# Softmax sums from pairs of key blocks, projections ahead of scores, and gate mixing in pieces

## The chip, the cores and the metric

The kernel runs on one core of a Trainium2 chip. The metric is the device time of one execution in microseconds, of which the median of several runs is taken. The engines are TensorE (PE, its weight loads PEld), VectorE (DVE), ScalarE (ACT), GpSimd (POOL) and SyncE (SP, which here issues DMAs).

## The reference

Four graph layers run one behind the other on x (4096 x 128, f32) with one adjacency matrix (4096 x 4096, about 5 entries a row). Each adds its result to x and normalizes over the features: a GCN with a nearest-neighbour graph, a transformer convolution, a convolution of two hops, and a framelet layer. The change lies in the second:

```python
q = (x @ Wq + bq).reshape(n, H, C)          # n = 4096, H = 4 heads, C = 32
k = (x @ Wk + bk).reshape(n, H, C)
v = (x @ Wv + bv).reshape(n, H, C)
attn = jnp.einsum('nhc,mhc->hnm', q, k) / sqrt(C)
neg = where(adj == 0.0, -inf, attn)
e = where(adj == 0.0, 0.0, exp(neg - max(neg, axis=-1)))
denom = jnp.sum(e, axis=-1, keepdims=True)
out = jnp.einsum('hnm,mhc->nhc', e / denom, v)
x_r = x @ Ws + bs
beta = sigmoid(concatenate([out, x_r, out - x_r]) @ Wb)
x = layernorm(x + beta * x_r + (1 - beta) * out)
```

## The kernel before

Rows are worked on in blocks of 128 (NB = 32 of them) and in chunks of 512 (NCH = 8 of them, BPC = 4 blocks each). The order of work is written out by hand in five instruction streams, one per engine, which meet at counting semaphores. Each engine takes its stream in order: an instruction that waits holds up all behind it on its engine.

**Projections** (`turn_kx`, `values`, `key_query` on TensorE, `halve` on ScalarE, `stack` on VectorE). For each chunk j there are eight projections (keys and queries of four heads). `key_query(j, i)` writes one of three PSUM banks, `halve` makes the low f16 half of it, VectorE adds both (L1443) into the keys kst or the queries. Some scores of query chunk 0 are interleaved: `first_units(j)` gives none for j = 0, eight for j = 1 to 3, 24 for j = 4 to 6 and 16 for j = 7, so one, three or two a projection. On TensorE's stream each projection is followed by its share of scores (L872 to L875).

**Scores and their maxima.** A row maximum is needed before the exponentials of a query chunk. `score` (L843) writes 128 queries x 512 keys of one head into one of two PSUM banks in turn (the ring: `ring_slot` waits until the use before last has been taken, `ring_free`), and VectorE's `take_score` (L1467) adds the mask and takes the maximum. A query block has 32 scores (4 heads x 8 key chunks). Masks are bf16 rows made from adjacency rows by `make_mask_part` (L1458), four parts a block, each behind a score with i % 8 == 3 (scores 3, 11, 19, 27) of the query block before. Block 0 of a chunk gets its mask at the start of the chunk. The adjacency rows (2 MB a block) come by SP into two buffers in turn, `adj_rows` and `maskb`; `next_rows(b)` waits until mask b - 2 is complete. `find_shift` and `place_shift` put the maxima into the queries.

**The attention loop** (L936 to L951) goes over query chunks c and key blocks kb, with g = 32 c + kb. In an iteration TensorE does: up to five scores of the next query chunk (PACE = 5, from kb = LEAD = 3 on; chunk 7 has none), in places two, one and two around the two `masked_scores` halves (each eight matmuls, L905 and L909); then `weigh_values(g - 1)`, the f32 products of the exponentials with V into bank 6 (L927) and with a matrix of ones into bank 7 (L931), 32 columns for each head. ScalarE's `exponentials` (L1103) fill one of two pairs of buffers in `work`, and wait until the block before last has been weighed.

**The end of a chunk.** ScalarE copies banks 6 and 7 (`copy_out`), TensorE transposes them in iteration kb = 1 of the next chunk (`turn_out`, L891), VectorE divides and forms the input of the gate (`take_out`, L1492 to L1508), ScalarE takes its exponential, and VectorE's `blend` (L1516 to L1527: two small operations, four with gate and output, one add to xres, four bn_stats, four bn_aggr) mixes and takes the statistics, as one piece behind score 15 of query block 0. In the last chunk VectorE normalizes chunks 0 to 6 and splits them into f16 halves in `maskb` (`finish`, L1530) for the product that follows the loop (L647 to L649).

## Time and profile before

| what | us |
|---|---|
| median of 3 runs | 3207.82 (3202.60 to 3212.86) |
| the profiled execution | 3193.62 |
| its span | 3191.8 |
| projections, 1060 to 1253.5 | 193.5 |
| attention loop, from 1253.5 to the next product at 2490.7 | 1237.2 |

Over the span TensorE is busy for 2834.4 us (89%), VectorE for 1904.2 (60%), ScalarE for 987.3 (31%), POOL for 150.2 (5%). Matmul ends are modelled and matmuls overlap, so the distance between starts says more than a busy time. A row of the timeline gives the start, the time that the instructions merged in it take, engine, line and operation, and in brackets how long the engine had been idle before it and what ended that. The table by stage gives for each engine the busy time and the number of instructions; PEclk is the granted TensorE clock as a share of 2.4 GHz. The other level is 1.2 GHz, 0.5.

### The profile page before, as it was taken

To read this page: it belongs to the slowest core of one execution; us is meant where nothing else is said; L and a number is where in the kernel's file an instruction comes from. 1 tells how busy PE (TensorE), PEld (TensorE's weight loads), DVE (VectorE), ACT (ScalarE), POOL (GpSimd) and SP (SyncE) were. 2 spreads that over 40 slices of the span, in tenths; PEclk is the share of its full clock that TensorE was granted. 3 is DMA by queue.
4 is the path that set the end of the run, shared out by engine and by line. 5 is a ranking of instruction groups with operands and counts; after the bars stand their busy time and mean duration, and the time that the engine had idled before them with its cause. 6 is when DMAs were issued, how large, how long until landed. Compare 5 with 4: busy or idle time off the path is not lost.

```text
span 3191.8 us, 43185 instructions
## 1 busy us (share of the span) xinstructions
PE 2834.4 (89%) x16669; PEld 1376.8 (43%) x16669; DVE 1904.2 (60%) x3872; ACT 987.3 (31%) x1143; POOL 150.2 (5%) x218
## 2 busy tenths in 40 slices
PE   5566897999699656999999999999999999999998
PEld 4445443222244322444444444444445444444444
DVE  7899636999735777757575757575742232540022
ACT  3344302444100322444444444444456101110000
POOL 2000000000176100000000000000000000000000
PEclk7788999999899798999999999999999999999999
DMA  9899992000498411111111111111020797979897
GB/s 347 320 385 389 384 391 89 0 0 0 165 401 347 159 57 43 54 64 54 64 53 64 54 63 54 63 54 63 31 83 1 294 391 304 389 308 386 321 389 296
DMA packets 69219, 588.40 MB, mean 184 GB/s; under 512 B 7456, under 2 KB 15648, under 8 KB 38992
## 3 DMA queue, kind: packets, MB, share of 16 engines
q1 hardware_dynamic: 51200, 505.43, 40.1%
q10 hardware_dynamic: 12944, 71.31, 5.9%
q0 software_dynamic: 4928, 9.61, 1.0%
q8 instruction: 103, 1.69, 0.2%
q14 instruction: 44, 0.36, 0.0%
HBM read 509.78 MB, written 76.55 MB: 184 GB/s over the span
## 4 chain that ended last, share of the span: by engine, by line
PE 65%; DVE 12%; issue 11%; DMA 6%; POOL 3%; ACT 2%; DVEq 0%; POOLq 0%; ACTq 0%
PE PS L647 8%; PE PS L649 8%; PE PS L648 8%; PE PS L927 8%; PE PS L931 7%; PE PS L843 6%; PE PS L905 6%; PE PS L909 6%; DMA adjT_tiles<-tiles 5%; DVE near L1467 5%; POOL adj_rows L610 3%; PE PS L640 2%; PE PS L831 1%; DVE tiles L1458 1%; PE PS L716 1%
## 5 line engine op out<-in xcount | busy, mean ns | idle before, releaser
L1467 DVE CUSTOM_DVE_ANT_0 near<-PS,tiles 128x512 bf16<-128x512 f32 x1024 | 671.0, 688 | 236.9 <-PE PS L843 235.4
L1103 ACT ACTIVATE work<-PS,zero 128x1024 f32<-128x1024 f32 x512 | 558.3, 1114 | 653.5 <-PE PS L909 652.6
L843 PE MATMUL PS<-R,qst 128*128 128x512 f16 x1024 | 347.1, 389 | 95.1 <-DVE rs_part L1467 93.4
L647 PE MATMUL PS<-tiles,XA 128*128 128x512 f16 x976 | 375.2, 384 | 36.5 <-issue 26.4
L905 PE MATMUL PS<-qst,R 128*128 128x256 f16 x2048 | 393.6, 274 | 2.1 <-DVE qst L1485 1.3
L909 PE MATMUL PS<-identb,tiles 128*128 128x256 bf16 x2048 | 392.3, 273 | 0.0
L648 PE MATMUL PS<-tiles,XA 128*128 128x512 f16 x976 | 374.6, 384 | 0.0
L649 PE MATMUL PS<-tiles,XA 128*128 128x512 f16 x976 | 373.9, 383 | 0.0
L640 PE MATMUL PS<-ident,tiles 128*128 128x128 f32 x1024 | 175.9, 339 | 127.6 <-DVE tiles L1157 109.8
L927 PE MATMUL PS<-work,XA 128*32 128x512 f32 x2048 | 275.9, 611 | 0.0
L931 PE MATMUL PS<-work,ones 128*32 128x512 f32 x2048 | 271.1, 601 | 0.0
L905 PEld LDWEIGHTS PS<-qst,R 128*128 128x128 f16 x2048 | 195.0, 98 | 136.5 <-ACT work L1103 56.1
L843 PEld LDWEIGHTS PS<-R,qst 128*128 128x128 f16 x1024 | 85.4, 97 | 350.9 <-DVE rs_part L1467 266.7
L640 PEld LDWEIGHTS PS<-ident,tiles 128*128 128x128 f32 x1024 | 152.6, 177 | 150.5 <-DVE tiles L1157 132.1
L909 PEld LDWEIGHTS PS<-identb,tiles 128*128 128x128 bf16 x2048 | 201.2, 98 | 24.1
L981 ACT ACTIVATE tiles<-PS 128x512 f16<-128x512 f32 x256 | 141.5, 600 | 177.5 <-DMA adjT_tiles<-tiles 102.3
L1013 ACT ACTIVATE work<-PS 128x512 f32<-128x512 f32 x48 | 28.6, 596 | 508.4 <-PE PS L649 457.6
L1157 DVE SCALAR_TENSOR_TENSOR tiles<-PS,tiles 128x512 f16<-128x512 f32 x256 | 163.1, 686 | 37.2 <-ACT tiles L981 36.3
L1050 ACT ACTIVATE tiles<-PS 128x1024 f32<-128x1024 f32 x128 | 123.1, 1027 | 172.1 <-DVE idx L1389 138.0
L647 PE MATMUL PS<-tiles,maskb 128*128 128x512 f16 x464 | 175.9, 379 | 0.0
L648 PE MATMUL PS<-tiles,maskb 128*128 128x512 f16 x464 | 175.9, 379 | 0.0
L649 PE MATMUL PS<-tiles,maskb 128*128 128x512 f16 x464 | 175.9, 379 | 0.0
(219 smaller groups left out, 2947.9 us busy)
## 6 DMA issues: line engine op xcount, KB each, us to landing
tiles<-adjT_tiles SPq DMA_DIRECT2D x168, 2048.0 KB, 9.6
tiles<-in_adj_dram SPq DMA_DIRECT2D x32, 2048.0 KB, 10.3
adjT_tiles<-tiles ACTq DMA_DIRECT2D x32, 2048.0 KB, 7.6
adj_rows<-in_adj_dram SPq DMA_DIRECT2D x16, 2048.0 KB, 8.3
maskb<-in_adj_dram SPq DMA_DIRECT2D x16, 2048.0 KB, 8.4
R<-adjT_tiles SPq DMA_DIRECT2D x2, 2048.0 KB, 10.3
query_chunks<-work SPq DMA_DIRECT2D x6, 512.0 KB, 2.6
qst<-query_chunks SPq DMA_DIRECT2D x6, 512.0 KB, 3.3
```

The source lines that it names most:

```text
L640: ins = pe.transpose(bank(c % TURN)[:, b * P:(b + 1) * P], src, ident[:, :])
L647: pe.matmul(y, x_hi, t_hi, start=start, stop=False, skip_group_check=True)
L648: pe.matmul(y, x_hi, t_lo, start=False, stop=False, skip_group_check=True)
L649: return pe.matmul(y, x_lo, t_hi, start=False, stop=stop, skip_group_check=True)
L843: pe.matmul(ring_slot("score", c, qb, h, t), qst[:, q % 2, h, qb * P:(qb + 1) * P], kst[:, h, t * CH:(t + 1) * CH], start=True, stop=True) ...
L905: pe.matmul(dst[:, i * 2 * P:(i + 1) * 2 * P], kst[:, h, kb * P:(kb + 1) * P], qst[:, c % 2, h, half * 2 * P:(half + 1) * 2 * P], start=(i ...
L909: ins = pe.matmul(dst.rearrange("p (h b q) -> p b h q", h=2, b=2)[:, i, :, :], masks[:, c % 2, 2 * half + i, kb * P:(kb + 1) * P], identb[ ...
L927: pe.matmul(head_rows(6, h), V[:, kb * F + C * h:kb * F + C * (h + 1)], weights_of(g, h), start=(kb == 0), stop=(kb == NB - 1), skip_group ...
L931: ins = pe.matmul(head_rows(7, h), ones32[:, :], weights_of(g, h), start=(kb == 0), stop=(kb == NB - 1), skip_group_check=True, tile_posit ...
L1103: act.activation(expo[:, 2 * (g % 2) + pr, :], PS[:, (2 + 2 * pr) * CH:(4 + 2 * pr) * CH], ACT.Exp, bias=zero1[:, :], scale=ATT_SCALE / SP ...
L1157: dve.scalar_tensor_tensor(tiles16[:, 2 + q % 2, 1, c, :], bank(c % 4), SPLIT, tiles16[:, 2 + q % 2, 0, c, :], ALU.mult, ALU.subtract)\
L1467: dve.tensor_tensor_reduce(out=junk[:, n % 2, :], in0=bank(n % 2), in1=mask_of(b)[:, t * CH:(t + 1) * CH], scale=1.0, scalar=-3.0e38, op0= ...
```

## The change

It has these parts.

- **Pairs.** There are four exponential buffers instead of two: two in `work` and two in `maskb`. A new stream on POOL, `add_pair(m)`, waits for the exponentials of blocks 2m and 2m + 1 and for the values product of 2m, and adds the second to the first in four pieces of 128x512 f32. `weigh_values` keeps only the values product. The ones product is `sum_weights(g)`, issued for g - 3 behind the values in each odd iteration, waiting for all four pieces. The last pair is not added: both of its blocks have their own ones product. Exponentials of g now wait for the values of g - 4 and for the sum of its pair.
- **Row buffers.** From block 4 on all adjacency rows go through `adj_rows`, and `next_rows(b)` waits until mask b - 1 is complete. SP loads one row block fewer before the loop, and blocks one later in each turn of the loop over chunks, so `load_skip` comes ahead of the first rows of the next chunk.
- **Projections.** `key_query(j, i + 1)` is issued ahead of the scores that belong to i.
- **Copies and the transposed output.** `copy_out` is split: bank 7 is copied by `copy_sums` ahead of the exponentials of kb = 2. `turn_out` moves from behind the values of kb = 1 to ahead of those of kb = 2.
- **Gate mixing.** `blend` is cut into seven pieces, placed behind scores 16, 18, ... 28 of query block 0.
- **End of the loop.** `finish` is cut into `normalize` and `split_out`. The splits wait for the last sum; two of them stand ahead of the last `take_out`, two ahead of the last `blend`, three behind it.

```diff
         xr_stage = work[:, 6 * CH:8 * CH].rearrange("p (s n) -> p s n", s=2)
-        expo = work[:, :].rearrange("p (s n) -> p s n", s=4)
+        expo = [t.rearrange("p (s a n) -> p s a n", s=2, a=2)[:, i, :, :]
+                for t in (work[:, :], maskb[:, :, :].rearrange("p s n -> p (s n)").bitcast(f32)) for i in range(2)]
...
+        def rows_of(b):
+            return row_bufs[b % 2 if b < BPC else 0]
...
             def next_rows(b):
-                sp.wait_ge(mask_made, PARTS * (b - 1))
+                sp.wait_ge(mask_made, PARTS * (b - 1 if b <= BPC else b))
                 load_mask_rows(b)
...
-                for b in range((c + 1) * BPC + 2, min(NB, (c + 2) * BPC + 2)):
+                for b in range((c + 1) * BPC + 1, min(NB, (c + 2) * BPC + 1)):
                     next_rows(b)
...
+            def add_pair(m):
+
+                pool.wait_ge(exp_done, 4 * m + 4)
+                pool.wait_ge(weighed, 2 * m + 1)
+                even, odd = expo[2 * m % 4], expo[(2 * m + 1) % 4]
+                for pr in range(2):
+                    for o in range(0, 2 * CH, CH):
+                        pool.tensor_tensor(even[:, pr, o:o + CH], even[:, pr, o:o + CH], odd[:, pr, o:o + CH],
+                                           ALU.add).then_inc(paired, 1)
+
+            for m in range(NPAIR - 1):
+                add_pair(m)
...
+                key_query(j, 0)
                 for i in range(2 * HEADS):
-                    key_query(j, i)
+                    if i + 1 < 2 * HEADS:
+                        key_query(j, i + 1)
                     for qb, h, t in units[i * each:(i + 1) * each]:
                         score(-1, qb, h, t)
...
+            def sum_weights(g):
+
+                m = g // 2
+                c, kb = divmod(g, NB)
+                if m < NPAIR - 1:
+                    pe.wait_ge(paired, 4 * (m + 1))
+                if kb == 0 and c >= 1:
                     pe.wait_ge(od_copied, 2 * c)
                 for h in range(HEADS):
...
                     ins = pe.matmul(head_rows(7, h), ones32[:, :], weights_of(g, h),
-                                    start=(kb == 0), stop=(kb == NB - 1), skip_group_check=True,
-                                    tile_position=(0, C * h))
-                ins.then_inc(weighed, 1)
+                                    start=(kb == 0), stop=(kb == NB - 2 and m < NPAIR - 1 or kb == NB - 1),
+                                    skip_group_check=True, tile_position=(0, C * h))
+                ins.then_inc(summed, 1)
...
-                    if c * NB + kb >= 1:
-                        weigh_values(c * NB + kb - 1)
-                    if c >= 1 and kb == LEAD - 2:
+                    if c >= 1 and kb == LEAD - 1:
                         turn_out(c - 1)
+                    g = c * NB + kb
+                    if g >= 1:
+                        weigh_values(g - 1)
+                    if g >= 3 and g % 2 == 1:
+                        sum_weights(g - 3)
+            sum_weights(NCH * NB - 2)
             weigh_values(NCH * NB - 1)
+            sum_weights(NCH * NB - 1)
             turn_out(NCH - 1)
...
-                if g >= 2:
-                    act.wait_ge(weighed, g - 1)
...
+                if g >= 4:
+                    act.wait_ge(weighed, g - 3)
+                    act.wait_ge(summed, (g - 4) // 2 + 1)
...
-                        if c >= 1 and qb == 0 and i == 2 * KT - 1:
-                            blend(c - 1)
+                        if c >= 1 and qb == 0 and i >= BLEND_AT and (i - BLEND_AT) % 2 == 0:
+                            if (i - BLEND_AT) // 2 < BLEND_PARTS:
+                                blend_part(c - 1, (i - BLEND_AT) // 2)
...
             for j in range(NCH - 1):
-                finish(j)
+                normalize(j)
+            dve.wait_ge(summed, NPAIR + 1)
+            split_out(0)
+            split_out(1)
             take_out(NCH - 1)
+            split_out(2)
+            split_out(3)
             blend(NCH - 1)
+            for j in range(4, NCH - 1):
+                split_out(j)
```

## Rows read from the trace of the kernel before

**Rows 1.** By stage: span, busy PE, PEld, DVE, ACT, POOL, clock, DMA, GB/s
```profile
1060.00:1253.50 193.50, 122.52 (x364) 52.63 (x364) 157.06 (x392) 55.09 (x74) 0.00 (x0) 0.91 0.23 88
1576.00:1737.00 161.00, 153.27 (x1195) 75.94 (x1193) 110.35 (x339) 73.44 (x69) 0.00 (x0) 1.00 0.16 58
```

**Rows 2.** Timeline of one key block (start us, us, engine, line, operation, idle before)
```profile
1701.24 1.06 PE L927 MATMUL PS<-work,XA 128*32 128x512 f32 x8
1702.12 1.04 PE L931 MATMUL PS<-work,ones 128*32 128x512 f32 x8
1703.10 0.60 PE L843 MATMUL PS<-R,qst 128*128 128x512 f16 x2
1703.52 0.69 DVE L1467 CUSTOM_DVE_ANT_0 near<-PS,tiles 128x512 bf16<-128x512 f32 x1 [1.08 <-PE PS L843]
1705.50 0.59 PE L843 MATMUL PS<-R,qst 128*128 128x512 f16 x2
1707.88 0.61 PE L843 MATMUL PS<-R,qst 128*128 128x512 f16 x2
```

**Rows 3.** Timeline, a block of the last chunk: its first masked scores and the next block's
```profile
2403.77 0.39 PE L905 MATMUL PS<-qst,R 128*128 128x256 f16 x2
2407.48 0.28 PE L905 MATMUL PS<-qst,R 128*128 128x256 f16 x1
```

**Rows 4.** Timeline of the projections: with three scores each, then with one
```profile
1180.07 0.75 DVE L1443 SCALAR_TENSOR_TENSOR work<-PS,bq,slots 128x512 f16<-128x512 f32 x1 [0.93 <-ACT slots L1089]
1181.71 1.02 PE L831 MATMUL PS<-work,slots 128*128 128x512 f32 x2
1183.59 0.75 DVE L1443 SCALAR_TENSOR_TENSOR work<-PS,bq,slots 128x512 f16<-128x512 f32 x1 [0.93 <-ACT slots L1089]
...
1117.97 0.76 DVE L1443 SCALAR_TENSOR_TENSOR R<-PS,bk,slots 128x512 f16<-128x512 f32 x1
1118.64 0.69 DVE L1467 CUSTOM_DVE_ANT_0 near<-PS,tiles 128x512 bf16<-128x512 f32 x1
1119.24 0.76 DVE L1443 SCALAR_TENSOR_TENSOR R<-PS,bk,slots 128x512 f16<-128x512 f32 x1
```

**Rows 5.** POOL operations by shape, its gathers, and one beside a VectorE add
```profile
L595 POOL MEMSET slots<- 128x1024 f32 x1 | 1.0, 951 | 0.1
L583 POOL TENSOR_SCALAR_AFFINE_SELECT ident<-ident 128x128 f32<-128x128 f32 x1 | 0.3, 282 | 0.2 <-POOL ident L581 0.2
...
L610 POOL DMA_INDIRECT adj_rows<-scaled_x_rows,idx_st x128: 940/948/1443, 862.9 to 1049.7; - x128
...
1011.93 0.69 DVE L1296 TENSOR_TENSOR work<-work,xres 128x512 f32<-128x512 f32 x1
1012.22 1.22 POOL L610 DMA_INDIRECT adj_rows<-scaled_x_rows,idx_st  x1 [0.30 <-issue]
```

**Rows 6.** DMA issues of the page, median us from issue to landing
```profile
adj_rows<-in_adj_dram SPq DMA_DIRECT2D x16, 2048.0 KB, 8.3
```

**Rows 7.** The mask parts by line, ns min/median/max
```profile
L1458 DVE TENSOR_SCALAR tiles<-maskb x64: 687/690/696, 1084.5 to 2314.8; 128x1024 bf16<-128x1024 f32 x64
```

**Rows 8.** Timeline around the output chain of a chunk and the first score
```profile
1892.67 0.26 DVE L1492 RECIPROCAL top<-PS 128x16 f32<-128x16 f32 x1 [7.28 <-PE PS L891]
1896.60 0.60 PE L843 MATMUL PS<-R,qst 128*128 128x512 f16 x2
1897.30 0.69 DVE L1467 CUSTOM_DVE_ANT_0 near<-PS,tiles 128x512 bf16<-128x512 f32 x1
```

**Rows 9.** Timeline around the gate mixing
```profile
1753.13 0.17 DVE L1516 TENSOR_SCALAR gate_b<-gate_e 128x4 f32<-128x4 f32 x1
1757.37 0.39 PE L843 MATMUL PS<-R,qst 128*128 128x512 f16 x1 [2.72 <-DVE rs_part L1467]
1759.26 1.95 PE L931 MATMUL PS<-work,ones 128*32 128x512 f32 x8
```

**Rows 10.** Timeline, first matmul of the product behind the attention loop
```profile
2490.74 0.39 PE L647 MATMUL PS<-adj_rows,maskb 128*128 128x512 f16 x1 [1.22 <-DVE slots L1498]
```

More of the change, by code:

```diff
@@ L46 @@
 PARTS = 4
+BLEND_PARTS = 7
+BLEND_AT = 16
+NPAIR = NCH * NB // 2
 K_AGG1, K_AGG2, K_HOP1, K_HOP2, K_FRM1, K_FRM2 = range(6)
@@ L924, in weigh_values @@
                 if kb == 0 and c >= 1:
+                    pe.wait_ge(od_copied, 2 * c - 1)
+                for h in range(HEADS):
+                    ins = pe.matmul(head_rows(6, h), V[:, kb * F + C * h:kb * F + C * (h + 1)],
+                                    weights_of(g, h), start=(kb == 0),
+                                    stop=(kb == NB - 1), skip_group_check=True, tile_position=(0, C * h))
+                ins.then_inc(weighed, 1)
+            def sum_weights(g):
[4 more added lines that the diff above has]
+                if kb == 0 and c >= 1:
                     pe.wait_ge(od_copied, 2 * c)
                 for h in range(HEADS):
[L927 to L930 removed]
                     ins = pe.matmul(head_rows(7, h), ones32[:, :], weights_of(g, h),
[L932 to L934 removed]
+                                    start=(kb == 0), stop=(kb == NB - 2 and m < NPAIR - 1 or kb == NB - 1),
+                                    skip_group_check=True, tile_position=(0, C * h))
+                ins.then_inc(summed, 1)
             for c in range(NCH):
@@ L1128, in _ @@
                 for kb in range(NB):
+                    if c >= 1 and kb == 2:
+                        copy_sums(c - 1)
                     for pr in range(2):
@@ L1530, in finish, with blend_part @@
-            def finish(j):
+            def blend_part(e, part):
+                x_e = by_block(xres[:, e * CH:(e + 1) * CH])
+                if part == 0:
+                    dve.wait_ge(gate_exp, e + 1)
+                    link(dve.tensor_scalar(gate_b[:, :], gate_e[:, :], -1.0, -1.0, ALU.mult, ALU.add))
+                    link(dve.reciprocal(gate_b[:, :], gate_b[:, :]))
+                elif part <= 2:
+                    for b in (2 * part - 2, 2 * part - 1):
+                        mark(dve.scalar_tensor_tensor(cat[:, b, 0, :], cat[:, b, 2, :], gate_b[:, b:b + 1],
+                                                      cat[:, b, 0, :], ALU.mult, ALU.add))
+                elif part == 3:
+                    settle()
+                    link(dve.tensor_tensor(x_e, cat[:, :, 0, :], x_e, ALU.add))
+                elif part <= 5:
+                    for b in (2 * part - 8, 2 * part - 7):
+                        mark(dve.bn_stats(st6[:, b, :], xres[:, (e * BPC + b) * F:(e * BPC + b + 1) * F]))
+                else:
+                    settle()
+                    for b in range(BPC):
+                        ins = dve.bn_aggr(mv_all[:, e * BPC + b, :], st6[:, b, :])
+                    ins.then_inc(avar_ready, 1)
@@ L1532, in finish, with normalize @@
+            def blend(e):
+                for part in range(BLEND_PARTS):
+                    blend_part(e, part)
+            def normalize(j):
                 for b in range(j * BPC, (j + 1) * BPC):
```

38 lines of the change are left out of this document (12 added, 26 removed).

## The prediction

> **What bounds the kernel now.** I read the busy time of each engine stage by stage, then the order of time inside one stage. In a score chunk of the attention loop [rows 1] TensorE is busy for 153 of 161 us and VectorE for 110, at a granted clock of 1.00. One key block there [rows 2] is 4.78 us of TensorE (1703.10 to 1707.88): two scores, eight masked-score matmuls, a score, eight more, two scores (the fourth score starts at 2.40, so eight masked matmuls take 0.87 and the third score stands at 1.31), then values (1701.24 to 1702.12, 0.88) and ones (to 1703.10, 0.98). VectorE waits 1.08 us for the first score, so TensorE sets the pace. In the last chunk, without scores, a block takes 3.71 [rows 3], TensorE again. The projection stage is different [rows 1]: VectorE 157 of 193.5 us, TensorE 123. From one projection with three scores to the next VectorE needs 3.52 us (1180.07 to 1183.59) and idles 0.93 before the second; the next projection matmul starts only at 1181.71, behind the third score. With one score per projection VectorE is fed and goes from one to the next in 1.27: 0.67 for the projection, 0.60 for a score [rows 4].
>
> **Projections ahead of scores.** With the next projection ahead of the scores, TensorE and ScalarE work under VectorE's scores, and the floor is VectorE's 0.67 + 3 x 0.60 = 2.5 instead of 3.52 [rows 4]. A query chunk j of 4, 5 or 6 has eight such steps, of which seven lie between two projections: 3 x 7 x 1.02 = 21.4 us. Chunk 7 has two scores each and pauses only on every second one, 0.3 x 4 = 1.3. Chunks 1 to 3 are at their floor, chunk 0 has no scores. **-22.7**, all on the path, because VectorE is the bound and nothing is added to it.
>
> **Ones product once a pair.** Of 256 ones products 129 stay (127 pairs, and the last two blocks singly). A block that drops it goes straight from values to the next score; the hand-over from the 32-column f32 matmuls (0.98 against 0.88 for values) [rows 2] still has to be paid once, so each removal is worth 0.88: **-111.8**.
>
> **The adds on POOL.** Four 128x512 f32 adds a pair. No row shows one. The nearest are [rows 5]: a memset of 128x1024 in 0.951 (0.48 for 512, one stream, the lower bound), and the affine select, 128x128 with one input and one output in 0.282. With a third of it taken as start (0.09) that is 1.5 ns an element; a second input stream at the memset's 0.93 makes 2.4 ns, so 1.3 us. The upper bound is 2.5, three such streams one behind the other at 1.5 ns and 0.2 start. I take 1.3 (the affine select reads SBUF as an add does). A pair then costs POOL 5.2 us. It may start when the values of the even block are done and the sums are wanted one pair of blocks later: 4.78 + 3.90 = 8.7 in score chunks, 3.71 + 2.83 = 6.5 in the last. Both cover it; without that cover each us of excess is one us a pair. The four rotating weight buffers add no wait for ScalarE: the sum that frees one stands ahead of the masked scores that the exponential needs.
> The GPSIMD Engine Reference of the Trainium skill (section 4.1, engine selection) speaks against this: elementwise adds belong on VectorE, GpSimd being some two times slower with two inputs. By section 3.1 (4497 ns for 2048 elements) an add would be an estimated 1.1 us, and the sum the same. Following that rule, VectorE would get four operations of 0.69 (such as that in [rows 5]) a pair, though it is the engine with less room.
>
> **Single row buffer.** The second adjacency-row buffer becomes weight buffers, so from block 4 on a row load is issued only when the mask before it is complete. Masks are made in four parts, behind scores 3, 11, 19 and 27 of a query block, so from part 4 of one mask to part 1 of the next there are eight scores: 1.6 blocks of (4.78 + 3.90) / 2 = 4.34, or 6.9 us. The part itself takes 0.6 of them (0.69, overlapping the next) [rows 7], and the load 8.3 us from issue to landing [rows 6], plus 0.3 of semaphores: VectorE stands 8.3 + 0.3 + 0.6 - 6.9 = 2.3 us too long. Queued behind the wait are the scores, and TensorE waits for their two banks. At score 35 (first of its block) the fourth score, wanted at 2.40, comes free at 4.6 and the fifth costs 0.4 more: 2.6 us. At score 67 (third of its block) two scores were already out, and 1.5 to 2.4 are left. Mean 2.1, twice a chunk (query blocks 1 and 2; mask 1 has the start of the chunk as cover), seven chunks: **+29**. Its bounds are 0 and 36.
>
> **Gate input one block later.** The attention output is transposed in block 2 of a chunk instead of block 1, ahead of the values. VectorE's chain on it runs from 1892.67 to 1897.30, 4.63 us [rows 8]; the first score was issued at 1896.60, almost at its end. Now the chain begins about 2 us ahead of the first score instead of 3.9: VectorE comes 3.3 us after that score, takes it in 0.6, and the third score, wanted at 1.31, waits 2.75 instead of 0.25. Six chunks: **+15**, bounds 0 and 20.
>
> **Mixing in seven pieces.** The gate mixing now holds VectorE from 1753.13 to 1756.64, 3.5 us, and TensorE stands 2.72 + 0.2 for it [rows 9]; shortly after it eight ones matmuls take 1.95 instead of 1.04, the lower clock level. Spread over 14 scores, VectorE has 14 x 0.6 + 3.5 + two mask parts 1.2 = 13.1 us of work in 2.8 blocks = 12.2, so about 0.9 us stays, with 0.8 for uneven spacing: 2.9 - 1.7, six times: **-7**. I book nothing for the clock, since the new pauses are as long as the old.
>
> **Less air for VectorE.** A block without ones leaves VectorE 3.90 - 3.05 = 0.85 instead of 1.73. Mask parts (0.6) and shift copies that fitted in before push TensorE a little: I take 1 us a chunk (0 to 3): **+7**.
>
> **POOL beside VectorE.** POOL's gather descriptors (0.94 to 0.95 as a rule) took 1.22 in the one that met a VectorE add with two SBUF inputs [rows 5]; others reach 1.44. VectorE's operation kept its 0.69. So the two engines meet at SBUF, and an add holds more of it than a descriptor. POOL works in 5.2 of 8.7 us, so it meets about 8 of the 12 mask parts of a chunk; at 0.4 each (the size of the stretch seen) that is 3 us a chunk, seven times: **+21**, bounds 0 and 8 x 1.3 x 7 = 73.
>
> **End of the loop.** The operand halves now share memory with the weights and wait for the last sum; two splits (1.15 each by their shape) stand in front of the output chain. TensorE begins the next product at 2490.74 [rows 10] about as before and then waits some 0.4 twice for its next quarters: **+1**.
>
> **Sum:** -22.7 - 111.8 + 29 + 15 - 7 + 7 + 21 + 1 = -68.5. The profiled execution (3193.6, span 3191.8) becomes 3125. It lies 14 below the median of the timed runs, 3207.8, on which the result is counted: 3139.
>
> **Rivals.** (a) *Waits swallowed.* Row loads and port cost nothing: -118.5, 3089. For it: VectorE has 50 idle us a chunk; against it: two banks of slack hold no 2 us.
> (b) *The port is held for whole operations.* VectorE then waits half an add, 0.65, at 8 mask parts (5.2 a chunk, 36 in place of 21) and at half of the five mixing steps with two SBUF inputs (1.6 x 6 = 10): +25, 3164. The stretched descriptor speaks for it, VectorE's unstretched 0.69 against it. SBUF - State Buffer of the Trainium skill (section on the two separate sides) states it as an exclusive lock for the whole instruction, when VectorE uses two ports; the mask part, 1024 f32 in 0.69 us, is faster than one element a cycle, so the trace agrees on that half.
> (c) *VectorE becomes the pace of the loop.* The 0.88 is lost in all score chunks and only the last chunk (15 x 0.88 = 13) and the projections gain: 3172. Against it are the 1.08 us that it waits per block.
> (d) *POOL becomes the bound, slower than before.* If an add with its waits takes over 2.2 us (8.7 / 4), the loop runs at 508 adds instead of at TensorE; it loses against before from 2.48 us (508 x 2.48 = 1260, the loop's 1237 from 1253.5 to 2490.7 plus the 23 gained). At 2.7: 508 x 2.7 - 1260 = +112, 3320. Only the upper bound [rows 5] speaks for it.
>
> **How the numbers follow.** Forecast 0.45, (a) 0.20, (b) 0.20, (c) 0.09, (d) 0.06. Forecast, (a) and (b) with the bounds of the small terms span 3085 to 3178; (c) falls into it and (d) is left out. A change under 0.3% (10 us) can't be told from none. Faster 0.92, same 0.02, slower 0.06.
>
> **What would show it.** Steps of 2.5 between projections; blocks alternating near 3.9 and 4.8; POOL adds near 1.3; VectorE waiting for the row load twice a chunk; the third score waiting behind the output chain; mask parts longer than 0.69 or late beside POOL. The forecast is wrong if an add is above 2.2, if the row wait is missing, or if blocks in score chunks don't alternate.

## The result, and the profile after

The changed kernel takes 3152.57 us (median of 4 runs, 3148.01 to 3155.43), the kernel before 3206.76 in the same series (4 runs, 3202.60 to 3212.86): a ratio of 0.983, interval 0.981 to 0.985, **faster by 1.7%**. It is inside the range of 3085 to 3178 and 13.6 us above the forecast of 3139.

Its profiled execution took 3155.2, with a span of 3153.4. A stage is measured here from its first instruction to the first of the next; the loop runs from its first masked score to the first matmul of the next product:

| stage | before | after | difference | forecast |
|---|---|---|---|---|
| ahead of the projections (no edit) | 1062.3 | 1079.2 | +16.9 | 0 |
| projections | 191.3 | 170.2 | -21.1 | -22.7 |
| attention loop | 1237.1 | 1202.0 | -35.1 | -46.8 |
| behind the loop | 701.1 | 702.0 | +0.9 | +1 |

The last row holds the prediction's term for the end of the loop, whose waits fall behind the first matmul of the next product. The first row varies from 1062 to 1083 among the profiled executions of this study, in code that all kernels share, so spans of single executions don't compare. The lengths of the loop compare within some 4 us: the kernel of experiment 1 has the loop of the kernel before unchanged, and took 1233.0 for it instead of 1237.1. The two edited stages give -56.2, the medians -54.2.

The whole loop in the table by stage (span, busy PE, PEld, DVE, ACT, POOL, clock, DMA, GB/s), before and changed:

```profile
1253.63:2490.74 1237.11, 1183.26 (x9180) 584.46 (x9180) 768.74 (x2352) 572.38 (x539) 0.00 (x0) 0.99 0.15 56
1249.41:2451.41 1202.00, 1098.41 (x8164) 555.66 (x8165) 815.45 (x2342) 573.61 (x539) 644.83 (x508) 0.98 0.17 60
```

TensorE is busy for 84.9 us less and idle for 49.7 us more (103.6 instead of 53.9).

The same table for the projections and two score chunks of the changed kernel:

```profile
1079.00:1249.00 170.00, 124.01 (x359) 52.08 (x357) 153.89 (x389) 54.70 (x73) 0.00 (x0) 0.90 0.21 83
1725.00:1878.00 153.00, 138.74 (x1041) 70.29 (x1039) 113.84 (x329) 71.73 (x69) 81.83 (x66) 1.00 0.17 61
1566.00:1725.00 159.00, 143.32 (x1042) 71.86 (x1041) 114.03 (x329) 71.88 (x68) 81.99 (x65) 0.97 0.17 60
```

Against [rows 1] VectorE is busy for 154 of 170 us in the projections and no longer starved. In a score chunk TensorE has lost 10 to 15 busy us, but the chunk has become only 2 to 8 shorter: 14 to 16 us are now idle, 8 before.

The timeline of the changed kernel, first the projections with three scores each, then TensorE through two key blocks:

```profile
1173.45 0.75 DVE L1488 SCALAR_TENSOR_TENSOR R<-PS,bk,slots 128x512 f16<-128x512 f32 x1
...
1175.95 0.75 DVE L1488 SCALAR_TENSOR_TENSOR R<-PS,bk,slots 128x512 f16<-128x512 f32 x1
...
1774.89 0.61 PE L864 MATMUL PS<-R,qst 128*128 128x512 f16 x2
...
1778.82 0.65 PE L864 MATMUL PS<-R,qst 128*128 128x512 f16 x2
...
1781.82 0.39 PE L864 MATMUL PS<-R,qst 128*128 128x512 f16 x1 [0.18 <-DVE rs_part L1512]
...
1783.03 1.04 PE L964 MATMUL PS<-maskb,ones 128*32 128x512 f32 x8
...
1784.00 0.60 PE L864 MATMUL PS<-R,qst 128*128 128x512 f16 x2
```

A step from one projection to the next takes 2.50 us, where it took 3.52 before [rows 4]. Key blocks alternate: 3.93 us without a ones product (1774.89 to 1778.82), 5.18 with one (to 1784.00; VectorE is late in it). In the view of single lines of the changed kernel (ns min/median/max), the adds, the mask parts, and what ended the idle time ahead of the latter (us in total, times):

```profile
L640 POOL TENSOR_TENSOR maskb<-maskb x252: 1257/1269/1774, 1266.0 to 2435.0; 128x512 f32<-128x512 f32 x126
...
L1503 DVE TENSOR_SCALAR tiles<-adj_rows x120: 680/690/1764, 1099.7 to 2287.1; 128x1024 bf16<-128x1024 f32 x120
...
  DMA adj_rows<-in_adj_dram: 14.9, 14
```

An add takes 1.27 us. The mask parts, 687 to 696 ns before [rows 7], reach 1764. The row load is late 14 times, by 1.07 us on average. The view of TensorE's waits in the loop (us in total, times, longest), of the kernel before and of the changed one:

```profile
PE PS L843 <- DVE rs_part L1467: 33.6, 65, 2.7
PE PS L849 <- DVE shift L1477: 11.0, 7, 1.6
```
```profile
PE PS L864 <- DVE rs_part L1512: 72.5, 111, 2.8
PE PS L870 <- DVE shift L1522: 20.0, 7, 2.9
```

TensorE's waits for VectorE in these two rows have doubled from 44.6 to 92.5 us. These 48 us are nearly all of its added idle time. Where they arise is seen in the timeline: where the maxima of a query block are turned into its shift, around the output chain, around the mixing, and at a late row load:

```profile
1511.16 1.25 DVE L1522 TENSOR_SCALAR shift<-shift 128x128 f16<-128x128 f32 x1
...
1725.48 0.26 DVE L1537 RECIPROCAL top<-PS 128x16 f32<-128x16 f32 x1 [7.06 <-PE PS L914]
...
1726.81 0.76 PE L864 MATMUL PS<-R,qst 128*128 128x512 f16 x2
...
1731.25 0.39 PE L864 MATMUL PS<-R,qst 128*128 128x512 f16 x1 [2.80 <-DVE rs_part L1512]
...
1743.23 4.95 POOL L640 TENSOR_TENSOR work<-work 128x512 f32<-128x512 f32 x4 [4.16 <-PE PS L950]
...
1747.28 1.31 DVE L1566 SCALAR_TENSOR_TENSOR slots<-slots,gate_b 128x128 f32<-128x128 f32 x2
...
1750.34 0.60 DVE L1566 SCALAR_TENSOR_TENSOR slots<-slots,gate_b 128x128 f32<-128x128 f32 x2
...
1792.42 4.96 POOL L640 TENSOR_TENSOR maskb<-maskb 128x512 f32<-128x512 f32 x4 [4.08 <-PE PS L950]
...
1796.51 1.42 DVE L1503 TENSOR_SCALAR tiles<-adj_rows 128x1024 bf16<-128x1024 f32 x1 [1.04 <-DMA adj_rows<-in_adj_dram]
...
1798.60 0.39 PE L864 MATMUL PS<-R,qst 128*128 128x512 f16 x1 [1.57 <-DVE rs_part L1512]
```

The output chain starts 1.3 us ahead of the first score, instead of 3.9 [rows 8], and the third score waits 2.80. Two of the four gate products of the mixing take 1.31 while POOL adds, the other two 0.60 when it doesn't. The mask part at 1796.51 began 1.04 late for its rows; POOL's fourth add ran until 1797.38, and the part ended 0.55 behind it, at 1797.93. The shift copy, 0.23 us in the kernel before, takes 1.25 beside an add.

### The profile page after: what moved, and what is told of

Its sections match the earlier page's. It is cut to its first block, busy times and chain, and to the rows that moved or that the text cites. A ratio compares the mean times of both kernels' runs of the same rounds, so it can differ in the third digit from the quotient of the medians.

```text
span 3153.4 us, 41807 instructions
## 1 busy us (share of the span) xinstructions
PE 2760.1 (88%) x15653; PEld 1348.7 (43%) x15653; DVE 1954.1 (62%) x3872; ACT 989.0 (31%) x1143; POOL 796.4 (25%) x726
## 4 chain that ended last, share of the span: by engine, by line
PE 56%; DVE 17%; issue 11%; DMA 10%; POOL 4%; ACT 1%; DVEq 0%; POOLq 0%; ACTq 0%
PE PS L668 8%; PE PS L670 8%; PE PS L669 8%; DVE near L1512 8%; PE PS L950 6%; DMA adjT_tiles<-tiles 6%; PE PS L928 5%; PE PS L932 5%; PE PS L864 5%; DMA adj_rows<-in_adj_dram 4%; POOL adj_rows L618 3%; PE PS L964 3%; DVE tiles L1503 2%; PE PS L661 2%; PE PS L737 1%
## 5 line engine op out<-in xcount | busy, mean ns | idle before, releaser
L864 PE MATMUL PS<-R,qst 128*128 128x512 f16 x1024 | 357.1, 391 | 107.3 <-DVE rs_part L1512 102.5
L640 POOL TENSOR_TENSOR work<-work 128x512 f32<-128x512 f32 x256 | 323.5, 1295 | 452.0 <-PE PS L950 385.9
L928 PE MATMUL PS<-qst,R 128*128 128x256 f16 x2048 | 400.5, 278 | 2.8 <-ACT work L1142 1.6
L932 PE MATMUL PS<-identb,tiles 128*128 128x256 bf16 x2048 | 400.0, 278 | 0.0
L640 POOL TENSOR_TENSOR maskb<-maskb 128x512 f32<-128x512 f32 x252 | 321.3, 1307 | 278.4 <-PE PS L950 256.6
L1142 ACT ACTIVATE maskb<-PS,zero 128x1024 f32<-128x1024 f32 x256 | 279.4, 1113 | 312.3 <-PE PS L932 311.5
L1142 ACT ACTIVATE work<-PS,zero 128x1024 f32<-128x1024 f32 x256 | 279.3, 1113 | 303.8 <-PE PS L932 303.8
L864 PEld LDWEIGHTS PS<-R,qst 128*128 128x128 f16 x1024 | 91.8, 98 | 377.3 <-DVE rs_part L1512 322.1
L613 POOL COPY idx_st<-near 128x4 uint32 (+1 forms) x32 | 7.0, 219 | 837.0 <-DMA scaled_x_rows<-R 836.9
L669 PE MATMUL PS<-tiles,maskb 128*128 128x512 f16 x464 | 176.0, 379 | 0.0
```

Source lines behind the costliest of these rows:

```text
L640: pool.tensor_tensor(even[:, pr, o:o + CH], even[:, pr, o:o + CH], odd[:, pr, o:o + CH], ALU.add).then_inc(paired, 1)
L669: pe.matmul(y, x_hi, t_lo, start=False, stop=False, skip_group_check=True)
L864: pe.matmul(ring_slot("score", c, qb, h, t), qst[:, q % 2, h, qb * P:(qb + 1) * P], kst[:, h, t * CH:(t + 1) * CH], start=True, stop=True) ...
L928: pe.matmul(dst[:, i * 2 * P:(i + 1) * 2 * P], kst[:, h, kb * P:(kb + 1) * P], qst[:, c % 2, h, half * 2 * P:(half + 1) * 2 * P], start=(i ...
L932: ins = pe.matmul(dst.rearrange("p (h b q) -> p b h q", h=2, b=2)[:, i, :, :], masks[:, c % 2, 2 * half + i, kb * P:(kb + 1) * P], identb[ ...
L1142: act.activation(expo[g % 4][:, pr, :], PS[:, (2 + 2 * pr) * CH:(4 + 2 * pr) * CH], ACT.Exp, bias=zero1[:, :], scale=ATT_SCALE / SPLIT ** ...
```

## The experiments

"Loop" is the stage of the table above. Each ratio is to the kernel before in the same series.

**1. Projections alone.**

```diff
+                key_query(j, 0)
                 for i in range(2 * HEADS):
-                    key_query(j, i)
+                    if i + 1 < 2 * HEADS:
+                        key_query(j, i + 1)
```

> The kernel before with only the projections issued one ahead of the scores. By the prediction's sum the projection stage loses 22.7 us (from 191.3 between its first transpose and the first masked score to some 169), with steps of 2.5 us between two projections that have three scores between them, and nothing else changes: ratio to before 0.993. If instead the step is bound by the three projection banks or by ScalarE's halves, steps stay above 3 us and the gain is under 10 us.

Measured: 3189.97 us, ratio 0.995 (0.993 to 0.998); projections 191.3 to 170.0, loop 1233.0. By the stage the projections give 21.3 us by themselves; forecast 22.7. The medians differ by only 15.2 us, with an interval of some 8 to 22, so the total bears the gain out less sharply than the stage does.

**2. Adds of 8 columns.** POOL's instructions and semaphores stay, their work goes. The sums are incomplete in this kernel, and the constant added to the denominators is 1. Against the changed kernel:

```diff
-                     (ones3[:, :], 1.0), (ones32[:, :], 1.0), (tiny1[:, :], 1e-30), (slots[:, 0:2, :], 0.0)]
+                     (ones3[:, :], 1.0), (ones32[:, :], 1.0), (tiny1[:, :], 1.0), (slots[:, 0:2, :], 0.0)]
...
-                        pool.tensor_tensor(even[:, pr, o:o + CH], even[:, pr, o:o + CH], odd[:, pr, o:o + CH],
+                        pool.tensor_tensor(even[:, pr, o:o + 8], even[:, pr, o:o + 8], odd[:, pr, o:o + 8],
```

> The changed kernel with every POOL add cut to 8 of its 512 columns (the sums are therefore mostly those of the even blocks, and the constant added to the denominators is 1 so that they stay finite); all waits stay. The prediction booked 3 us a chunk (21 us) for POOL beside VectorE. If adds and VectorE's operations exclude each other at SBUF and this costs what was booked, the loop gets 15 to 25 us shorter and mask parts go back from up to 1.76 to 0.69 us. If the exclusion costs as much as rival (b) has it, 40 us or more. If it hides in VectorE's idle time, under 7 us.

Measured: 3100.00 us, ratio 0.969 (0.965 to 0.973); loop 1150.2. So the work of POOL's adds costs the loop **51.8 us** (1202.0 - 1150.2), though TensorE waits for POOL in hardly any place. The mask parts by line, TensorE's waits, the whole loop, and a score behind a late row load, in this kernel:

```profile
L1503 DVE TENSOR_SCALAR tiles<-adj_rows x120: 682/689/695, 1085.9 to 2225.6; 128x1024 bf16<-128x1024 f32 x120
```
```profile
PE PS L864 <- DVE rs_part L1512: 46.9, 92, 2.5
PE PS L870 <- DVE shift L1522: 11.0, 7, 1.6
```
```profile
1235.41:2385.58 1150.17, 1083.26 (x8164) 552.42 (x8165) 760.38 (x2342) 573.45 (x539) 91.62 (x508) 0.99 0.17 63
```
```profile
1461.90 0.39 PE L864 MATMUL PS<-R,qst 128*128 128x512 f16 x1 [1.02 <-DVE rs_part L1512]
```

The parts are back at 689 ns, the waits in the two rows at 57.9 us, 34.6 less. TensorE's whole idle time is 66.9 us, 36.7 less; the other 15.1 of the 51.8 are in the length of the matmuls themselves (last section).

This kernel also shows what two other terms cost when no add is in the way. VectorE is late for its rows 14 times (14.5 us in all), and TensorE's waits at the scores that stand behind them, two in each query chunk, add up to 12.5 us (0.9 each; the kernel before has none there, the changed one 18.0). The third score behind the output chain waits 2.48 in six chunks, 14.9 us.

**3. Every block with its own ones product, no adds.** The rest of the change stays.

```diff
                     if g >= 3 and g % 2 == 1:
                         sum_weights(g - 3)
+                        sum_weights(g - 2)
...
-            for m in range(NPAIR - 1):
-                add_pair(m)
```

> The changed kernel without the pairing: POOL adds nothing and both blocks of a pair have their own ones product, all else (four buffers, one row buffer, later transposed output, mixing in pieces) stays. Against the changed kernel this adds 127 x 0.88 = 112 us of TensorE and takes away the 21 us booked for POOL and part of the 29 us for the row load, whose cover gets longer (8 scores in 7.7 us instead of 6.9, so 0.8 us less of each wait): some 80 us longer than the changed kernel, so slightly above the kernel before less the projections (ratio to before about 1.00 to 1.01). If TensorE's saved time had gone into waits on VectorE (rival (c)), it would be less than 30 us longer.

Measured: 3202.34 us, ratio 0.999 (0.996 to 1.001); loop 1251.44, against 1237.11 before. So the other edits of the loop cost 14.3. The pairing without the adds' work is worth 101.3 (to 1150.17), with it 49.4 (to 1202.01). The expectation of some 80 missed: the adds' work takes half of the gain.

**4. Mask parts behind scores 3, 7, 11 and 15** instead of 3, 11, 19 and 27, so that the row load has 4.0 key blocks where it had 1.6.

```diff
-                        if i % KT == 3 and qb + 1 < BPC:
-                            make_mask_part((c + 1) * BPC + qb + 1, i // KT)
+                        if i % 4 == 3 and i < 16 and qb + 1 < BPC:
+                            make_mask_part((c + 1) * BPC + qb + 1, i // 4)
```

> The changed kernel with the four mask parts behind scores 3, 7, 11 and 15 of a query block instead of 3, 11, 19 and 27, so that the next row load has 20 scores to hide in instead of 8. The 14 waits of VectorE for a row load (14.9 us in the profile after) should go. If each was also TensorE's, as predicted, the loop gets 12 to 29 us shorter; if VectorE's idle time had swallowed them, it stays within 5 us, or gets longer where the parts now fall closer together.

Measured: 3137.58 us, ratio 0.980 (0.976 to 0.984); loop 1193.6, and no wait for a row load is left. The whole loop, by stage:

```profile
1234.27:2427.84 1193.57, 1090.91 (x8165) 553.95 (x8165) 827.73 (x2342) 573.46 (x539) 654.20 (x508) 0.98 0.17 61
```

The loop is 8.4 us shorter, but TensorE is idle for 102.7 us where it was 103.6: nearly all of the gain is in the length of the matmuls, which also differ by 4.8 us between the two kernels with the same loop code (1183.26 before, 1178.50 in experiment 1). One query chunk of each kernel ran at a granted clock of 1.00, and took 152.7 us in the changed one and 152.8 here. TensorE's waits at the two late loads of each chunk fell from 18.0 to 6.0 us, but the mask parts moved: 48 of them are lengthened by an add, 37 in the changed kernel, and new waits stand behind them. So the 8.4 us aren't the price of the single row buffer; the 12.5 of experiment 2 are nearer to it.

**5. The same, and the attention output transposed between the two masked-score halves** (the mask edit of experiment 4 is not repeated).

```diff
                    masked_scores(c, kb, 0)
+                    if c >= 1 and kb == LEAD - 1:
+                        turn_out(c - 1)
...
-                    if c >= 1 and kb == LEAD - 1:
-                        turn_out(c - 1)
```

> The changed kernel with mask parts behind scores 3, 7, 11, 15 and, in addition, the transposes of the output between the two masked halves of key block 2 instead of behind both. By the prediction's reading of the output chain this starts VectorE's chain 0.87 us earlier, so the third score waits 2.8 - 0.9 = 1.9 us, six times: the loop some 5 us shorter than with the masks alone (1193.5), near 1188. If TensorE has to wait for ScalarE's copy of the sums there, nothing is gained.

Measured: 3143.45 us, ratio 0.981 (0.978 to 0.985); loop 1197.8, against 1193.6. No gain, where some 5 us were expected. The chain comes earlier but now meets the adds of the pair before; the third score waits about as long (2.69). Whether a place without adds would do better wasn't tried.

**6, 7. Shorter and longer adds**: eight of 128x256 and two of 128x1024 a pair, with the same sum of work.

```diff
-                    for o in range(0, 2 * CH, CH):
-                        pool.tensor_tensor(even[:, pr, o:o + CH], even[:, pr, o:o + CH], odd[:, pr, o:o + CH],
+                    for o in range(0, 2 * CH, 256):
+                        pool.tensor_tensor(even[:, pr, o:o + 256], even[:, pr, o:o + 256], odd[:, pr, o:o + 256],
```

The sum waits for eight pieces, or for two.

> The changed kernel with each POOL add cut into two of 256 columns (eight instructions a pair instead of four, the same data). The runs so far put POOL's presence at 52 us of the loop. If VectorE waits for the POOL instruction in progress to end (an exclusive hold for a whole instruction), the hold is some 0.7 instead of 1.3 us and 10 to 25 us of the 52 come back. If the two share bandwidth, or POOL's total work counts, the loop stays at 1202 or gets longer by the second start of each add.

> The opposite size: two POOL adds of 1024 columns a pair instead of four of 512. With a hold for the whole instruction VectorE meets holds of 2.5 us: the loop gets 15 to 50 us longer than 1202, and single mask parts take up to 3 us. With shared bandwidth it stays within 5 us.

Measured: 3139.86 us with 256, ratio 0.979 (0.975 to 0.983), loop 1184.1; 3174.36 with 1024, ratio 0.992 (0.989 to 0.995), loop 1228.5. By line, the adds and the mask parts, of 256 and then of 1024:

```profile
L640 POOL TENSOR_TENSOR work<-work x512: 716/727/1179, 1261.6 to 2427.0; 128x256 f32<-128x256 f32 x171
...
L1503 DVE TENSOR_SCALAR tiles<-adj_rows x120: 680/691/1269, 1101.9 to 2272.2; 128x1024 bf16<-128x1024 f32 x120
```
```profile
L640 POOL TENSOR_TENSOR work<-work x128: 2344/2353/2804, 1250.0 to 2457.4; 128x1024 f32<-128x1024 f32 x128
...
L1503 DVE TENSOR_SCALAR tiles<-adj_rows x120: 681/690/2861, 1091.5 to 2301.6; 128x1024 bf16<-128x1024 f32 x120
```

The worst mask part is 0.58 us over its own 0.69 beside adds of 0.73, 1.07 over beside adds of 1.27, 2.17 over beside adds of 2.35. It is always a little under one add: VectorE waits for the rest of a POOL instruction. The ends say it more exactly: of the mask parts of the loop 34, 37 and 32 are lengthened by over 0.1 us, beside adds of 256, 512 and 1024, and each of them ends 0.55 us (0.548 to 0.554) behind the end of an add, whatever the add's length. A pair needs more of POOL with 256 (5.8 against 5.1 us), and still the loop is 17.9 shorter. A toll proportional to POOL's work would have made it longer.

**8. The adds on VectorE**, one piece ahead of each of the first four scores of every second key block, POOL idle.

```diff
+                        u = qb * PER_BLOCK + i
+                        if u % (2 * PACE) < 4 and u // (2 * PACE) < 13:
+                            add_piece(c * NB // 2 + u // (2 * PACE), u % (2 * PACE))
                         take_score(c, qb, i // KT, i % KT)
```

> The changed kernel with the four adds of a pair on VectorE (one ahead of each of the first four scores of every second key block) and POOL idle, as the Trainium skill's engine selection would have it. VectorE's adds take 0.69 each, 2.8 us a pair or 44 us a chunk on top of its 102 to 110 us of busy time: with the ones product once a pair a chunk of TensorE is 145 us, so VectorE's 150 become the pace. Expected: chunks of 155 to 165 us, the loop longer than with POOL (1202) by 10 to 50 us, although no instruction meets another at SBUF. If VectorE's idle time can take them (chunks under 153), the adds belong there.

Measured: 3228.95 us, ratio 1.007 (1.005 to 1.009), slower than before; loop 1282.7, or 80.7 longer than with the adds on POOL. The groups of VectorE in its loop (busy, mean ns, idle before):

```profile
L1510 DVE CUSTOM_DVE_ANT_0 near<-PS,tiles 128x512 bf16<-128x512 f32 x896 | 596.9, 686 | 83.7 <-PE PS L862 81.3
L1599 DVE TENSOR_TENSOR work<-work 128x512 f32<-128x512 f32 x256 | 172.2, 687 | 43.3 <-ACT work L1140 35.5 <-PE PS L948 7.3
L1599 DVE TENSOR_TENSOR maskb<-maskb 128x512 f32<-128x512 f32 x252 | 167.9, 687 | 26.8 <-ACT maskb L1140 26.3
```

One add takes 0.687 us there, half of POOL's time, but 508 of them are 349 us, and the time that VectorE waits for a score falls from 158 in the changed kernel to 81. The loop is longer than the 10 to 50 us that were expected. Part of it is this placement: VectorE stands 70.1 us ahead of its adds, mostly for exponentials, and is busy for 144 of the 168 us of a query chunk. So these runs show POOL ahead of this placement by 80.7 us; whether adds placed later in VectorE's stream would still lose wasn't tried.

**9. Each add twice.** The extra wait keeps the second behind the first. The odd blocks count double in the sums, and the sum waits for eight pieces.

```diff
                                            ALU.add).then_inc(paired, 1)
+                        pool.wait_ge(paired, 8 * m + 4 * pr + o // CH * 2 + 1)
+                        pool.tensor_tensor(even[:, pr, o:o + CH], even[:, pr, o:o + CH], odd[:, pr, o:o + CH],
+                                           ALU.add).then_inc(paired, 1)
```

> Every POOL add is done twice, one behind the other (so the second block counts double in the sums: the output is changed, the work of the other engines is not). A pair then holds POOL for 8 x 1.30 us and a semaphore wait of some 0.05 each, about 10.7 us, against 8.7 us of TensorE for two score blocks. Rival (d) of the prediction, that POOL can be the bound: the loop of 1202.0 us runs at POOL's pace, 127 x 10.7 = 1360 us, some 155 more than the changed kernel, slower than before (ratio about 1.03). If the ones product had more slack than two blocks, or POOL's adds ran faster back to back, the loop stays under 1300 us.

Measured: 3413.45 us, ratio 1.067 (1.062 to 1.072), loop 1463.1. POOL is the bound, and the loop is longer than expected by 100 us. Most of the last chunk, which has no scores, and the operations of VectorE (min/median/max) in this kernel:

```profile
2549.00:2707.00 158.00, 115.92 (x858) 55.88 (x856) 53.52 (x60) 67.51 (x66) 148.54 (x118) 0.90 0.05 18
```
```profile
L1515 DVE CUSTOM_DVE_ANT_0 near<-PS,tiles x1024: 649/686/694, 1104.6 to 2517.3; 128x512 bf16<-128x512 f32 x171
...
L1554 DVE CUSTOM_DVE_ANT_0 slots<-slots,wb_sb x32: 557/1494/1511, 1437.4 to 2712.3; 128x384 f32<-128x384 f32 x32
...
L1565 DVE TENSOR_SCALAR gate_b<-gate_e x8: 171/1116/1178, 1462.0 to 2715.1; 128x4 f32<-128x4 f32 x8
...
L1576 DVE BATCH_NORM_STATS2 st<-xres x32: 274/278/295, 1473.4 to 2718.0; 128x6 f32<-128x128 f32 x32
```

In the last chunk POOL works 149 of 158 us; in most score chunks it works 167 of some 186. Over the loop it waits 79.5 us for the values products of the even blocks, which stand behind the sums in TensorE's stream, and these wait for POOL. A bound computed as adds times duration leaves this ring out. The second group shows which operations POOL holds up: not the score that reads PSUM (at most 694), not the bn_stats (278), but the gate product with two SBUF inputs (1494 instead of 557) and an operation on four columns (1116 instead of 171).

**10. Masks early and adds of 256 together**, the edits of experiments 4 and 6:

```diff
-                        if i % KT == 3 and qb + 1 < BPC:
+                        if i % 4 == 3 and i < 16 and qb + 1 < BPC:
...
-                    for o in range(0, 2 * CH, CH):
+                    for o in range(0, 2 * CH, 256):
```

> The changed kernel with both remedies: mask parts behind scores 3, 7, 11 and 15, and eight POOL adds of 128x256 a pair. Alone they shortened the loop from 1202.0 to 1193.5 (8.5) and to 1184.1 us (17.9). If the row load wait and the hold of VectorE beside POOL are two causes in different places, the gains add up: 1175.6. If the earlier masks gained by meeting POOL at other moments, and not by the load, they gain nothing more here: 1184.

Measured: 3122.09 us, ratio **0.974** (0.970 to 0.978), loop 1170.2: 31.8 shorter than in the changed kernel, where both alone gave 26.3. This version is faster than both kernels. The two edits aren't independent, though. Beside adds of 256 the earlier masks take 9.0 us off TensorE's idle time in the loop (91.8 in experiment 6, 82.8 here), beside adds of 512 only 0.9. The earlier masks paid in waits only when the adds that they meet were short.

**11. The same with adds of 128x128** in the chunks that have scores.

```diff
-                    for o in range(0, 2 * CH, 256):
+                    wd = 128 if m < NPAIR - NB // 2 else 256
+                    for o in range(0, 2 * CH, wd):
```

> As the one before, with sixteen adds of 128x128 a pair in the chunks that have scores and of 128x256 in the last. If VectorE waits for the rest of one POOL instruction each time, shorter instructions cost less: 1024, 512 and 256 columns gave 1228.5, 1202.0 and 1184.1 us of loop, and 8 columns (next to no work) 1150.2, so 128 should give about 9 us less than 256. POOL takes 0.748 us for 256 and 1.30 for 512, so a start of about 0.2 and some 0.47 for 128: 16 x 0.47 = 7.6 us a pair, under the 8.7 us of two score blocks. Rival: the share of the time in which POOL holds the memory grows with the starts, and the gain is none or negative.

Measured: 3153.91 us, ratio 0.984 (0.980 to 0.988), loop 1203.1, so 33 longer than with 256. The estimate from 1024, 512 and 256, some 9 us shorter, fails here. Timeline at an output chain, and the waits for POOL:

```profile
1715.47 6.68 POOL L641 TENSOR_TENSOR work<-work 128x128 f32<-128x128 f32 x16
...
1720.64 2.06 DVE L1550 TENSOR_TENSOR slots<-slots 128x512 f32<-128x512 f32 x1
...
1725.77 0.61 PE L865 MATMUL PS<-R,qst 128*128 128x512 f16 x1 [3.84 <-DVE rs_part L1513]
```
```profile
PE PS L965 <- POOL work L641: 6.9, 7, 1.9
PE PS L965 <- POOL maskb L641: 6.8, 6, 1.7
```

A difference that takes VectorE 0.69 by itself takes 2.06: it waits 1.37, three adds of 0.46, and ends at 1722.70, 0.55 behind the last add of the run (1715.47 + 6.68). The worst mask part is 1.22 over its own time. So VectorE isn't always let in between back-to-back adds of this length. POOL needs more time in all (6.7 us a run, 7.6 where VectorE got in), and TensorE waits 13.7 for it; with 256 it was 2.5.

**12. The gate mixing in one piece again**, behind score 15.

```diff
-                        if c >= 1 and qb == 0 and i >= BLEND_AT and (i - BLEND_AT) % 2 == 0:
-                            if (i - BLEND_AT) // 2 < BLEND_PARTS:
-                                blend_part(c - 1, (i - BLEND_AT) // 2)
+                        if c >= 1 and qb == 0 and i == 2 * KT - 1:
+                            blend(c - 1)
```

> The changed kernel with the gate mixing in one piece behind score 15 of query block 0 again. By the prediction the seven pieces gain 7 us, so the loop is 1209 us instead of 1202.0. Rival: each piece by itself can wait for POOL, and the pieces fall among the scores in which the block has less air, so cutting the mixing gains nothing, and the loop is at 1202 or below.

Measured: 3184.21 us, ratio 0.993 (0.991 to 0.995), loop 1231.8. Cutting the mixing is worth **29.8 us** here, where 7 was booked. Timeline of one mixing in this kernel:

```profile
1590.54 4.99 POOL L640 TENSOR_TENSOR work<-work 128x512 f32<-128x512 f32 x4 [4.68 <-PE PS L950]
...
1592.19 0.86 DVE L1562 TENSOR_SCALAR gate_b<-gate_e 128x4 f32<-128x4 f32 x1
...
1593.30 2.90 DVE L1566 SCALAR_TENSOR_TENSOR slots<-slots,gate_b 128x128 f32<-128x128 f32 x4
...
1598.89 1.22 PE L864 MATMUL PS<-R,qst 128*128 128x512 f16 x2 [5.17 <-DVE rs_part L1512]
...
1600.04 1.94 PE L950 MATMUL PS<-work,XA 128*32 128x512 f32 x8
```

The mixing has grown from 3.5 us [rows 9] to 6.0 (1592.19 to 1598.16) beside the adds, TensorE's stall from 2.72 to 5.17, and the eight matmuls behind it take 1.94 instead of 1.06.

## Why the prediction was right, and where its terms missed

The change is faster; the forecast lay 68.8 us under the median before, and -54.2 came. Three terms of the sum were mis-sized: POOL beside VectorE cost 30.8 us more than booked, the row load 16.5 less, and the cut mixing gained 5.0 more. That only 11.7 us of miss remain in the loop is luck in good part, because these errors cancel. Term by term:

| term | forecast | measured | from |
|---|---|---|---|
| projections ahead | -22.7 | -21.1, alone -21.3 | stage table, experiment 1 |
| ones product once a pair, less air | -111.8 + 7 = -104.8 | -101.3, or -106.2 without the 4.9 us of row waits that it adds | experiment 3 against 2 |
| single row buffer | +29 | **+12.5** (18.0 beside the adds) | waits behind late rows, experiment 2 |
| gate input later | +15 | 6 x 2.48 = 14.9 (16.8 beside the adds) | third score, experiment 2; no wait there before |
| mixing in pieces | -7 | 5.0 - 17.0 = **-12.0** | waits at scores 17 to 31, experiment 2 and before |
| POOL beside VectorE | +21 | **+51.8** | experiment 2 |
| loop | -46.8 | -35.1 | -106.2 + 12.5 + 14.9 - 12.0 + 51.8 = -39.0 |
| end of the loop | +1 | +0.9 | stage table |

The waits are sums over the seven query chunks of the trace, scores counted from 0 in a chunk; the 3.9 us between -39.0 and -35.1 are of the size by which the same loop varies.

**The step that failed first is "POOL beside VectorE", at 0.4 a meeting.** The size was taken from a descriptor that had grown by 0.28; but VectorE isn't slowed, it waits for the rest of POOL's instruction. Four things show it: every lengthened mask part ends 0.55 us behind the end of an add; the excess of the worst one follows the length of one add (0.58, 1.07, 2.17 us beside 0.73, 1.27, 2.35); the loop gets shorter when the same sum is done in shorter instructions, down to 256 columns (1228.5, 1202.0, 1184.1); and an operation on four columns suffers nearly as much as one on 1024. This is the mechanism of rival (b). SBUF — State Buffer of the Trainium skill (section Who interferes with whom) states that a VectorE instruction with two SBUF inputs contends with a GpSimd instruction that reads SBUF, that one in a two-port mode does too, and that the later of the two is blocked for the whole instruction. The trace agrees, down to the scores from PSUM that are never held (694 ns at most).

The places were only half foreseen, by rival (b) too, so that its price of 21 + 25 = 46 is near the 51.8 partly by luck. Mask parts lengthened by 20.4 us in all in the loop (95.8 against 75.4), no more than the forecast had for them alone. Not on the list were the shift copies. They bring about half of the 36.7 us of TensorE's idle time that the adds add: 9.3 where TensorE waits for the shift itself, and 8.9 at the third score of the last query block of each chunk. The difference in the output chain (1.02 instead of 0.69) wasn't on it either.

**The row load wait** exists at the 14 places that the prediction names, but VectorE stood 1.07 for it, not 2.3: the load took 7.8 us instead of 8.3, and eight scores last longer than 6.9, since a pair of key blocks takes 9.11 (1774.89 to 1784.00) and not 8.68. TensorE lost 0.9 for each without the adds, not 2.1. The prediction rejected rival (a) with "two banks of slack hold no 2 us", which wasn't the wait that came.

**The third score** behind the output chain waits not at all in the kernel before, where the prediction has 0.25; its 2.75 for the changed kernel came as 2.80, of which 0.32 are the adds' (2.48 without their work).

**The mixing** shows that terms aren't independent. In one piece its stall under the adds is 5.17 instead of 2.72, so the cut is worth 29.8 in this kernel, where it is worth 12.0 without their work. Without the cut the loop gains 5.3 us (1231.8 against 1237.1): nearly nothing of it would have been left.

**The rivals.** (a) fell: the waits beside POOL aren't swallowed. (c) fell: without the adds' work the loop is 86.9 shorter than before, so VectorE doesn't set its pace. (d) isn't the case at 1.27 us an add, and doubling it shows its condition was right and its price too low: 2.6 us an add, and a loop of 1463 instead of 508 x 2.6 = 1321. For the placement of the adds, GPSIMD Engine Reference of the Trainium skill (section 4.1) would have VectorE do them; with the placement tried here that loses by 80.7 us of loop, as VectorE is the engine that TensorE waits for.

## What to carry to other kernels

Work given to an idle POOL is paid by VectorE. Here the mask parts, the shift copies, the gate products and the other operations with two SBUF inputs were held, those with an input from PSUM were not. Price it as half to a whole POOL instruction at each held operation that someone waits for, small ones too. Cut POOL's instructions, but measure how far: 256 columns gained 17.9 us over 512, and 128 lost 33 against 256. With POOL at work, also cut VectorE's long sequences into pieces between the operations that TensorE waits for. Check a term by a kernel that keeps the instructions and drops the work: it separated 52 us that the sum had hidden behind errors of the other sign. And before a shorter loop is put down to a remedy, look whether the waits got shorter: with the earlier masks they didn't.

## What the runs showed of the hardware that wasn't expected

**Short adds in a row.** With 128 columns (0.46 us an add) VectorE can wait for several of them: 1.37 us for the difference, 1.22 at worst for a mask part, whereas with 256 to 1024 columns no mask part waited longer than one add. Which pause between two adds would let VectorE in wasn't tried.

**The clock gives back or takes some us a chunk.** The table by stage of the kernel with early masks and adds of 256, two chunks with the same work, and one chunk of the kernel with adds of 128:

```profile
1405.00:1558.00 153.00, 141.16 (x1038) 70.69 (x1036) 112.41 (x329) 71.36 (x68) 92.79 (x129) 0.98 0.17 61
1710.00:1860.00 150.00, 138.34 (x1038) 70.06 (x1037) 112.13 (x329) 71.40 (x68) 92.89 (x129) 1.00 0.17 62
```
```profile
1718.00:1876.00 158.00, 143.77 (x1044) 71.56 (x1042) 113.21 (x329) 72.00 (x68) 112.93 (x259) 0.97 0.16 59
```

At a granted clock of 1.00 (2.4 GHz throughout) the chunk takes 150.0 us, at 0.98 it takes 153.0. The lower level is seen behind long pauses: after the stall of 5.17 in experiment 12, and after that of 3.84 in experiment 11, matmuls run at the lower level (1.2 GHz): eight value products in 1.94 instead of 1.06, one score in 0.61 instead of 0.39. Of the 33 us between the adds of 128 and of 256, TensorE's busy time is 17.8 (1105.2 against 1087.4 over the loop) and its waits for POOL 11.2. The prediction booked nothing for the clock; in experiment 2, too, 15.1 of the 51.8 us are busy time of TensorE (1098.4 against 1083.3, at a granted clock of 0.978 and 0.988). So a wait removed can give back more than its own length; some of it is chance, as the same loop code differs by 4.8 us of busy time between two kernels (granted clock 0.988 and 0.992).
